# Attention scores of head pairs on the two 64-row halves of TensorE, with two masked copies of Q in place of four, and a new order of all engines

**Profiler page.** The page is one execution under the profiler, slowest core; times in us unless marked ns, Lnnn a source line. Parts: engine busy times, 40 slices in busy tenths (PEclk is TensorE's granted clock), DMA queues, the critical chain, the costliest instruction groups (busy, mean ns, idle before and its releaser), DMA issues.

```text
span 2548.9 us, 51369 instructions
## 1 busy us (share of the span) xinstructions
PE 2357.5 (92%) x17488; PEld 1943.7 (76%) x17488; DVE 1899.2 (75%) x6079; ACT 1709.8 (67%) x5309; POOL 1818.5 (71%) x1902
## 2 busy tenths in 40 slices
PE   0489999999999999999999999999999999997874
PEld 0278888888888888888888888888888888875653
DVE  6358787878787878878787878787878788666542
ACT  0267777777777777777777777777777777763431
POOL 4786777777777786877777877777777864334776
PEclk9899999999999999999999999999999999998997
DMA  3713031312122222212131313121221110003653
GB/s 117 274 37 102 25 107 26 107 26 90 46 67 66 68 65 67 66 36 97 29 108 25 108 25 108 26 84 51 66 67 34 30 26 26 6 7 100 173 162 97
DMA packets 107329, 181.40 MB, mean 71 GB/s; under 512 B 23748, under 2 KB 46406, under 8 KB 106960
## 3 DMA queue, kind: packets, MB, share of 16 engines
q1 hardware_dynamic: 73296, 110.87, 13.2%
q0 software_dynamic: 33792, 67.45, 9.8%
HBM read 89.54 MB, written 90.78 MB: 71 GB/s over the span
## 4 chain that ended last, share of the span: by engine, by line
PE 64%; POOL 20%; issue 8%; ACT 4%; DVE 2%; DMA 1%; POOLq 0%; DVEq 0%; SPq 0%
PE psum L1117 57%; POOL grams L571 7%; PE psum L1136 5%; POOL gr L609 3%; POOL out L636 3%; PE psum L1185 2%; POOL rstd L582 2%; POOL routed_rows L623 2%; ACT qm L689 1%; POOL side_rstd L589 1%; ACT squares L663 1%; ACT hid L722 1%; ACT qkT L687 0%; DMA out<-h,e_id 0%; DMA out<-side_n,e_id 0%
## 5 line engine op out<-in xcount | busy, mean ns | idle before, releaser
L571 POOL DMA_INDIRECT grams<-gram_table,idx_all x768 | 780.4, 1016 | 198.9 <-issue 191.1
L1117 PE MATMUL psum<-xT,lw 128*128 128x256 f32 x1920 | 482.8, 386 | 1.3 <-ACT xT L675 1.2
L582 POOL TENSOR_TENSOR rstd<-ss,con 128x2 f32<-128x2 f32 x320 | 234.5, 735 | 233.3 <-ACT squares L663 231.4
L1117 PE MATMUL psum<-lw,hid 128*128 128x129 f32 x3072 | 393.7, 276 | 1.0 <-ACT hid L722 1.0
L1117 PE MATMUL psum<-qm,qkT 128*128 128x512 f32 x768 | 375.2, 611 | 8.5 <-ACT qm L689 5.6
L1117 PEld LDWEIGHTS psum<-lw,hid 128*128 128x128 f32 x3072 | 369.8, 192 | 4.6 <-ACT hid L722 1.6
L1117 PEld LDWEIGHTS psum<-xT,lw 128*128 128x128 f32 x1920 | 340.4, 191 | 34.3 <-ACT xT L675 1.7
L609 POOL TENSOR_TENSOR gr<-ms,con 128x8 f32<-128x8 f32 x192 | 323.3, 1684 | 53.0 <-DVE ms L977 50.7
L722 ACT ACTIVATE hid<-psum,par 128x256 f32<-128x256 f32 x768 | 316.3, 471 | 41.6 <-PE psum L1117 38.1
L689 ACT ACTIVATE qm<-psum,con 128x256 f32<-128x256 f32 x768 | 301.9, 489 | 0.0
L1117 PE MATMUL psum<-lw,xT 128*128 128x256 f32 (+1 forms) x1536 | 291.5, 332 | 0.7 <-ACT xT L675 0.7
(11 more groups left out here) (187 smaller groups left out, 4880.0 us busy)
## 6 DMA issues: line engine op xcount, KB each, us to landing
routed_rows<-pad SPq DMA_DIRECT2D x265, 264.0 KB, 4.4
grams<-expert_w SPq DMA_DIRECT2D x44, 321.0 KB
grams<-gram_table,idx_all POOLq DMA_INDIRECT x768, 2.7
grams<-routed_rows SPq DMA_DIRECT2D x44, 264.0 KB
xb<-x SPq DMA_DIRECT2D x32, 256.0 KB, 3.6
lw<-layer_w SPq DMA_DIRECT2D x1, 2503.5 KB, 12.3
routed_rows<-row,slot POOLq DMA_INDIRECT x128, 2.4
con<-consts SPq DMA_DIRECT2D x1, 1339.5 KB, 6.3
```

Source lines behind the costliest of these rows:

```text
L571: pool.indirect_dma_start(grams[s][:, g, c, :], None, gram_table, bass.IndirectOffsetOnAxis(ap=idx_all[:, g, at:at + 1], axis=0))\
L582: pool.tensor_tensor(rstd[s][:, CS[h]], ss[s][:, CS[h]], const("half")[:, 0:2], ALU.pow)\
L1117: return pe.matmul(dst, lhsT, rhs, start=start, stop=stop)
```

**Timings so far.**

| | before |
|---|---|
| median of three runs | 2551.11 us |
| profiled execution, its time / its span | 2550.85 / 2548.9 us |
| TensorE matmul (PE) busy | 2357.5 us, 92% |
| TensorE weight load (PEld) busy | 1943.7 us, 76% |
| VectorE (DVE) busy | 1899.2 us, 75% |
| ScalarE (ACT) busy | 1709.8 us, 67% |
| GpSimd (POOL) busy | 1818.5 us, 71% |
| granted TensorE clock, mean | 0.983 |

**Task.**

```python
Q = _xpos(einsum('bsh,nhd->bnsd', X, WQ), False)
K = _xpos(einsum('bsh,nhd->bnsd', X, WK), True)
V = einsum('bsh,nhd->bnsd', X, WV)
A = einsum('bnsd,bntd->bnst', Q, K) * D[None]      # D: causal decay, g**(n - m)
Y = einsum('bnst,bntd->bnsd', A, V)
```

**Change tried.** Each 64-row half of the partitions holds a pair of heads. Two masked copies of Q are written, one with the even heads kept and one with the odd heads, and for each chunk two matmuls are issued, one on rows 0 to 63 and one on rows 64 to 127, each of 64 rows by 256 columns, with outputs in two different banks of PSUM. A bank now holds two heads of two chunks instead of four heads of one chunk; VectorE's two mask operations keep their size, and the product with V reads its scores from the new places and waits for both masks. The points of the steps are new in every part.

```diff
-LAGS = ((0, 12.38), (28.17, 40.59))
+LAGS = ((0, 11.91), (28.43, 40.35))
...
+    c[:, CONST["parity"]] = (i[:, None] // HD) % 2 == np.arange(2)[None, :]
...
                 act.activation(qkT[s][:, h].rearrange("p a c n -> p (a c n)"), bank_b(s, h), ACT.Copy)
-                for n in range(HEADS):
-                    last = act.activation(qm[s][:, h, n, :], bank_b(s, h)[:, 0:2 * P], ACT.Copy,
-                                          scale=const("heads")[:, n * HD:n * HD + 1])
+                for j in range(2):
+                    last = act.activation(qm[s][:, h, j, :], bank_b(s, h)[:, 0:2 * P], ACT.Copy,
+                                          scale=const("parity")[:, j:j + 1])
                 last.then_inc(qkT_s[s], 1)
-                yield (20.84, 19.27, 18.79)[l]
+                yield (19.57, 18.37, 17.67)[l]
...
                 for i in range(2):
-                    mm(chunks((a, b)[i]), qkT[s][:, h, 1, i, :], qm[s][:, h, :, chunk(i)]).then_inc(sc_p[s], 1)
-                yield (19.35, 18.04, 18.74)[l]
+                    for r in range(2):
+                        part = slice(64 * r, 64 * r + 64)
+                        last = mm((a, b)[r][:, i * 2 * P:(i + 1) * 2 * P].rearrange("p (j q) -> p j q", j=2),
+                                  qkT[s][part, h, 1, i, :], qm[s][part, h, 0:2, chunk(i)])
+                        if i == 1:
+                            last.then_inc(sc_p[s], 1)
+                yield (18.66, 15.63, 15.83)[l]
 
                 pe.wait_ge(kv_s[s], nth(k, 2, h))
-                pe.wait_ge(sc_s[s], nth(k, 4, 2 * h))
+                pe.wait_ge(sc_s[s], nth(k, 4, 2 * h + 1))
...
-                    pe.wait_ge(sc_s[s], nth(k, 4, c))
                     for n in range(HEADS):
                         d = slice(n * HD, (n + 1) * HD)
-                        last = mm(a[d, chunk(i)], V[s][:, c, d], A[s][:, h, i, n, :], False, i == 1)
+                        last = mm(a[d, chunk(i)], V[s][:, c, d], A[s][:, h, n // 2, 2 * i + n % 2, :], False, i == 1)
```

More of the change, by code:

```diff
@@ L58 @@
 DONE = 1 << 20
-LATER_GATHERS = (8.16, 13.29, 18.32, 29.07, 53.32, 54.86, 60.54, 79.31, 82.83, 96.37, 105.71, 109.59)
-LAGS = ((0, 12.38), (28.17, 40.59))
+LATER_GATHERS = (7.05, 12.5, 21.34, 22.17, 59.24, 65.47, 86.1, 94.55, 101.98, 104.91, 113.22, 119.36)
+LAGS = ((0, 11.91), (28.43, 40.35))
 TILE = 512
@@ L85 @@
     ("before", P), ("gram_scale", NG), ("gram_valid", NG), ("vocab", 1), ("token", CH), ("rank", E),
-    ("region", E), ("half", 16), ("tile", 64), ("gram_row", NG)])
+    ("region", E), ("half", 16), ("tile", 64), ("gram_row", NG),
+    ("parity", 2)])
 PARAM, PARAM_COLS = columns([
@@ L592, in embed @@
             def embed(it, s, h):
-                yield 46.56
+                yield 53.27
                 side_norm_rstd(it, s, 0, h)
-                yield 55.56
+                yield 68.34
                 pool.wait_ge(x0_ss[s], nth(it, 2, h))
@@ L601, in attend @@
                 k = it * LAYERS + l
-                yield (2.93, -3.28, -3.65)[l]
+                yield (-27.44, 1.36, -0.11)[l]
                 if l:
@@ L606, in attend @@
                 c = slice(h * n, (h + 1) * n)
-                yield (20.76, 17.49, 17.63)[l]
+                yield (24.36, 21.76, 21.39)[l]
                 pool.wait_ge(y_ms[s], nth(k, 2, h))
@@ L612, in feed @@
                 k = it * LAYERS + l
-                yield (-0.55, -2.59, -0.19)[l]
+                yield (2.5, 0.22, -0.19)[l]
                 norm_rstd(it, s, 2 * l, h)
             def route(it, s, h):
-                yield 1.47
+                yield 10.35
                 side_norm_rstd(it, s, 1, h)
-                yield 70.3
+                yield 98.01
                 pool.wait_ge(r_slot[s], nth(it, 2, h))
@@ L649, in embed @@
             def embed(it, s, h):
-                yield 32.26
+                yield 28.58
                 act.wait_ge(accT_p[s], nth(it, 2, h))
                 act.activation(side_T[s][:, TS[h]], bank_b(s, h)[:, 0:2 * P], ACT.Copy).then_inc(accT_s[s], 1)
-                yield 47.17
+                yield 46.4
                 act.wait_ge(h0_p[s], nth(it, 2, h))
                 act.activation(h0[s][it % 2][:, CS[h], :], chunks(bank_b(s, h))[:, 0:2, :], ACT.Copy).then_inc(h0_s[s], 1)
-                yield 58.08
+                yield 62.88
                 act.wait_ge(x0_s[s], nth(it, 2, h))
@@ L678, in attend @@
                 k = it * LAYERS + l
-                yield (2.57, 6.09, 5.96)[l]
+                yield (3.94, 3.9, 3.94)[l]
                 norm_T(it, s, 2 * l, h, bank_a(s, h), param("ln1_w", l), param("ln1_b", l))
-                yield (7, 8.26, 8.86)[l]
+                yield (6.61, 8.56, 7.69)[l]
                 act.wait_ge(proj_p[s], nth(k, 4, 2 * h + 1))
@@ L684, in attend @@
                 act.activation(tg[s][:, TS[h]], bank_a(s, h)[:, 2 * P:], ACT.Tanh, scale=0.5).then_inc(tg_s[s], 1)
-                yield (13.06, 12.73, 11.63)[l]
+                yield (12.27, 11.97, 8.14)[l]
                 act.wait_ge(qkT_p[s], nth(k, 2, h))
                 act.activation(qkT[s][:, h].rearrange("p a c n -> p (a c n)"), bank_b(s, h), ACT.Copy)
-                for n in range(HEADS):
-                    last = act.activation(qm[s][:, h, n, :], bank_b(s, h)[:, 0:2 * P], ACT.Copy,
-                                          scale=const("heads")[:, n * HD:n * HD + 1])
+                for j in range(2):
+                    last = act.activation(qm[s][:, h, j, :], bank_b(s, h)[:, 0:2 * P], ACT.Copy,
+                                          scale=const("parity")[:, j:j + 1])
                 last.then_inc(qkT_s[s], 1)
-                yield (20.84, 19.27, 18.79)[l]
+                yield (19.57, 18.37, 17.67)[l]
                 act.wait_ge(y_p[s], nth(k, 2, h))
@@ L695, in attend @@
                                scale=float(HD) ** -0.5).then_inc(y_sq[s], 1)
-                yield (24.89, 24.28, 23.58)[l]
+                yield (24.26, 23.57, 21.54)[l]
                 n = CH * HEADS // 2
@@ L701, in attend @@
                    .then_inc(y_rb[s], 1)
-                yield (27.81, 27.37, 25.91)[l]
+                yield (26.38, 25.13, 23.43)[l]
                 act.wait_ge(rT_y[s], nth(k, 2, h))
@@ L705, in attend @@
                                scale=param("gn_w", l)).then_inc(z_a[s], 1)
-                yield (32.85, 30.34, 33.48)[l]
+                yield (31.38, 29.07, 28.52)[l]
                 act.wait_ge(y1_s[s], nth(k, 2, h))
@@ L711, in feed @@
                 k = it * LAYERS + l
-                yield (-71.44, 3.64, 4.99)[l]
+                yield (-178.95, 1.09, 1.69)[l]
                 act.wait_ge(n_rstd[s][h], nth(it, OWN, 2 * l))
                 norm_apply(s, h, Y1, rstd)
-                yield (5.94, 5.85, 8.36)[l]
+                yield (4.57, 4.25, 3.52)[l]
                 norm_T(it, s, 2 * l + 1, h, bank_b(s, h), param("ln2_w", l), param("ln2_b", l))
                 for m in range(2):
-                    yield ((8.11, 8.8, 9.96), (10.19, 9.03, 9.97))[m][l]
+                    yield ((7.9, 9.09, 8.23), (9.38, 9.35, 8.92))[m][l]
                     act.wait_ge(f_p[s], nth(k, 4, 2 * h + m))
@@ L724, in feed @@
                     last.then_inc(f_s[s], 1)
-                yield (14.14, 13.47, 13.63)[l]
+                yield (14.94, 12.23, 15.95)[l]
                 if l < LAYERS - 1:
@@ L730, in route @@
             def route(it, s, h):
-                yield 23.33
+                yield 23.06
                 act.wait_ge(rT_p[s], nth(it, 2, h))
@@ L905, in embed @@
             def embed(it, s, h):
-                yield 18.2
+                yield 2.41
                 dve.wait_ge(x_in[s], (it + 1) * 16)
@@ L915, in embed @@
                     if g in (2, 4):
-                        yield (18.49, 19.39)[g // 2 - 1]
+                        yield (4.2, 5.88)[g // 2 - 1]
                     for i, c in enumerate(half_chunks(h)):
@@ L926, in embed @@
                         last.then_inc(acc_step[s][h], 1)
-                yield 51.19
+                yield 49.55
                 dve.wait_ge(h0_s[s], nth(it, 2, h))
                 side_norm_moments(it, s, 0, h, h0[s][it % 2])
-                yield 57.99
+                yield 61.11
                 side_norm_apply(it, s, 0, h, h0[s][it % 2], X0[s][:, :, 1:WIDE]).then_inc(x0_s[s], 1)
@@ L936, in attend @@
                 a, b = bank_a(s, h), bank_b(s, h)
-                yield (1.17, 2.95, 3.97)[l]
+                yield (2.28, 2.46, 1.52)[l]
                 if l == 0:
@@ L943, in attend @@
                     norm_apply(s, h, X, rstd)
-                yield (8.82, 9.44, 9.84)[l]
+                yield (7.38, 8.39, 6.59)[l]
                 dve.wait_ge(proj_p[s], nth(k, 4, 2 * h))
@@ L951, in attend @@
                 dve.tensor_tensor(qk[s][:, cs, :], qk[s][:, cs, :], qk2[s][:, h], ALU.add).then_inc(rope[s], 1)
-                yield (12.11, 11.71, 11.98)[l]
+                yield (8, 10.23, 6.61)[l]
```

(55 more changed lines are left out.)

**Effect.** Run time went down by 2.2%.

The kernel takes 2496.57 us (median of 8 runs, 2493.8 to 2500.77) against 2552.18 us before on the same chip (8 runs): a ratio of 0.9784, 95% interval 0.9773 to 0.9795. It is 55.6 us faster; 132 us had been forecast (157 less 25), with a range that ended at 2475 us.

What follows compares the result with a forecast made beforehand. The prediction took TensorE to bound the steady middle, busy 598.33 of 600 us. From 2551 us it took 157 for the scores and added 25 for new holes: 2419 us, range 2375 to 2475.

Steps and rivals of the forecast that it cites:

- overlap of column quarters: TensorE: sixteen column-quarter instructions took 0.57 us against 0.54 for four on the whole array; row halves were expected to overlap too.
- the 25 us allowed for new holes: Order of all engines: 1% of the span, 25 us, taken as lost to new holes.
- the score term: Scores of each half layer on TensorE: about 1.0 us in place of 1.82, 0.82 x 192 = 157 us gained.
- a loss at the start and at the turn of the two passes: Scores on row halves: the loss expected in the overlap, included in the about 1.0 us per half layer.
- The forecast's way to the other side: Scores on TensorE: halves run in turn, new order adds holes of about 0.6%, 2566 us; chance of slower 0.05.
- lie off that path: Two masked copies removed from ScalarE, 151.0 us in all: off TensorE's path and worth little by themselves.
- what bounds the middle: Steady middle, 1500 to 2100 us: TensorE bounds the kernel, busy 598.33 of 600 us.
- the last part with the experts: End of the kernel: TensorE busy 94.63 of 149 us, expected not to change.

**Why the direction was right and the size wrong.**

**The main cause of the gain: two matmuls of 64 rows run at the same time on the two halves of TensorE's array.** The prediction took this from an overlap of column quarters in the trace and expected the scores of a half layer to hold TensorE about 1.0 us in place of 1.82. They hold it 1.06 us, against 1.77 in the median. With both matmuls of a chunk put on the same 64 rows, and all else as in the new kernel, the scores took 1.92 us and the kernel 2637.1 us, slower than before: 140.6 us of time hang on the overlap. The Trainium skill, page "TensorE: Matmul & The Clock Gate", Part 3, says that matmuls on distinct row groups run concurrently and start some 4 ns apart; by the trace the two halves start 5 to 7 ns apart in 720 of 768 pairs and 33 to 36 in the others, which agrees in kind, and two halves are worth 1.92 / 1.06 = 1.8 times here.

Of the 132 us that were forecast 76 are missing: 21 in the scores themselves, up to 36 at their neighbours, and about 20 beyond the 25 us allowed for new holes, of which some 11 no run assigns.

**First step that failed: the size of the score term, 157 us, left out what it costs TensorE to go from the whole array to its halves and back.** The forecast allowed for a loss at the start and at the turn of the two passes, not for the neighbours. The scores themselves gave (1.77 - 1.06) x 192 = 136 us, 21 less than forecast: the 1.82 was read from one half layer, and 1.0 was a little short. Beside them, four full-array instructions between two visits took 0.64 us where the same four take 0.45 among full-array work, and the weight load behind a visit (the scores of one half layer) began only 0.33 us after the end of the last one, with no other engine named. A tiny full-array matmul between the two chunks of a half layer, against the same one ahead of them, showed the price of one more round trip: 2580.6 against 2522.6 us, 58 us or 0.30 us each. A part of a visit's own round trip lies inside the 1.06 us: in most visits of the trace the four pairs start 0.32, 0.22 and 0.22 us apart and the next instruction 0.31 us behind the last pair, so some 0.2 us by this estimate. The part outside, by the 0.19 us of those four instructions, is up to 36 us of the 157. A sign of it stood in the trace of before. The forecast took 0.54 us for what four instructions over the whole array take and set the 0.57 us of the column quarters against it; but those four stand right ahead of the quarters. Four among full-array work take 0.45 us, as above, and the 0.09 us more are the last one of the four, which holds TensorE 0.21 us in the median in place of 0.11: an estimate of what the change of tiling costs on the way in.

**Second step that failed: 25 us, 1% of the span, given back for new holes.** What the scores gave, less that part, is about 100 us, and the time fell by 55.6; so some 45 us went elsewhere. Directly seen are 11.5 us of idle TensorE in a stretch of 600 where 1.7 were, 1.6% more, which over the some 2,100 us in which all streams run is 34 us by this estimate. The remaining 11 us or so no run assigns. The kernel before kept TensorE 99.7% busy in that stretch, and the prediction treated the order as a small correction. It is not: the new work with the old points took 2595.5 us, slower than before by 43, with TensorE waiting 69.6 of 1600 us for the masks at a step that now needs both of them; the new points with the old work took 2626.1 us, 73 slower than before, with waits for the four copies and for the norms that ScalarE spreads. The same work differs by 99 us with the points. So the change is one thing of two parts that pay only together. The forecast's way to the other side, halves that run in turn and holes of 0.6%, for 2566 us, was too mild by 71 us as well: the run with both matmuls on the same rows took 2637.1.

**Third step that failed: that the two copies taken from ScalarE "lie off that path".** This one does not explain the shortfall; it erred the other way. ScalarE was and is not full (449 of 600 us before, 424 after). But with the two copies put back, written ahead of the two that are used, the kernel took 2557.3 us, 60.7 us more than after: the scores start later, and TensorE waited 21.2 us in the middle for them in place of 1.5. The copies stand in the chain between the transposes and the scores, and with the new points that chain has no time to spare. Whether the place or the load of the copies costs the time was not tried apart: no run wrote two more copies behind the ones that are used. Nor was it tried what two copies less are worth by themselves, with the scores and the points of before; there TensorE waited 4.4 us for the copies from 500 to 2100 us.

**Right:** what bounds the middle, the direction, the overlap, and that the last part with the experts stays as it is (94.6 and 95.4 us of TensorE in the last 149).

**Open:** which chain makes the remaining holes. VectorE's load is the smaller part: without the sine part of the rotation, 1.37 us of VectorE less in each half layer, the kernel took 2483.9 us, only 12.7 less. TensorE's waits in the new kernel are named, 26.8 us of 1600, and most stand at two steps: a matmul of the router that needs a bank from which VectorE still reads scores for the masks (12.1), and the transposes of the norms that ScalarE spreads (10.7). Whether other points for these two steps would close them was not tried.

**What to carry to other kernels.**

Matmuls with a short contraction, put on the two row halves of the array, ran 1.8 times as fast here as on the same rows; count a round trip between tilings, 0.30 us here, against each visit, and let visits be few and long. In a program whose engines issue in a fixed order, a full TensorE says what the present order achieves, not that the other engines have slack: here a change of durations needed its own order, and operations of an engine with spare time counted because they stand ahead of the matmul that waits: 151 us of copies put back cost 61. To know what part of such a change pays, cross the parts: work with the old order, order with the old work.

**What the runs showed that was not expected.**

The crossing between the whole array and its 64-row halves has a price: one more round trip in each half layer cost 58 us, 0.30 us each. The weight load behind the scores is not hidden: in the timeline it starts together with its matmul, where the load of the same group among full-array matmuls of the kernel before started 0.11 us ahead of it. The eight score instructions on the same 64 rows took 1.92 us, more than the 1.77 of the four long instructions of 128 rows with as many columns in all. With no engine full but TensorE, other points for the same work moved the time by 99 us, and 0.8 us of copies more ahead of the scores of each half layer by 61.
